# Adding layer 3's key mask: seeding the score banks from ScalarE instead of a TensorE product

**Profiler page.** One profiled execution on the slowest core, in us unless ns is written; L12 is line 12 of the kernel. 1 busy time (PEld: TensorE's weight loads), 2 busy tenths in 40 slices (PEclk: granted clock), 3 DMA queues, 4 the chain that ended last, 5 costly groups with the idle time before them and its releaser, 6 DMA issues. The chain is left out here.

```text
span 1176.1 us, 23888 instructions
## 1 busy us (share of the span) xinstructions
PE 1058.7 (90%) x7426; PEld 764.0 (65%) x7426; DVE 902.1 (77%) x2320; ACT 571.4 (49%) x1236; POOL 638.8 (54%) x952
## 2 busy tenths in 40 slices
PE   6999887888998889999999997999999999999643
PEld 4666564555666679767677766779866666665413
DVE  3999966999997668677788876667667777777395
ACT  2555533555554335355555543235345555554564
POOL 2555553433254745288766778735146767776203
PEclk8999997999998899999999999999999999999865
DMA  7997020000000136300000000026200000000002
GB/s 198 386 400 294 1 83 1 1 2 2 4 27 24 35 83 172 114 23 21 20 21 20 26 19 30 28 63 169 67 13 19 19 21 19 18 6 1 1 0 71
DMA packets 71555, 74.16 MB, mean 63 GB/s; under 512 B 9866, under 2 KB 57492, under 8 KB 71316
## 3 DMA queue, kind: packets, MB, share of 16 engines
q1 hardware_dynamic: 65300, 60.13, 16.0%
q0 software_dynamic: 6144, 12.64, 3.7%
HBM read 26.97 MB, written 45.78 MB: 62 GB/s over the span
## 5 line engine op out<-in xcount | busy, mean ns | idle before, releaser
L1302 DVE TENSOR_REDUCE nmax<-S 128x16 f32<-128x1024 f32 (+1 forms) x128 | 139.3, 1088 | 83.9 <-PE S L2031 80.8
L785 POOL TENSOR_TENSOR arena<-arena,zinv 128x1024 f32<-128x1024 f32 (+1 forms) x96 | 154.9, 1613 | 65.0 <-DVE zinv L1394 64.3
L2031 PEld LDWEIGHTS OX<-arena,pT 128*128 128x128 f32 x1280 | 151.0, 192 | 45.4 <-issue 44.8
L2031 PE MATMUL OX<-arena,pT 128*128 128x128 f32 x1280 | 165.7, 281 | 5.6 <-ACT pT L1080 5.6
L2031 PE MATMUL S<-arena,xT 128*128 128x512 f32 (+1 forms) x320 | 160.2, 599 | 1.1 <-ACT arena L1050 0.8
L1080 ACT ACTIVATE pT<-PT 128x512 f32<-128x512 f32 x224 | 123.7, 596 | 59.0 <-PE PT L2254 58.5
L753 POOL TENSOR_TENSOR inverse<-moments,eps 128x2 f32<-128x2 f32 (+1 forms) x111 | 21.7, 195 | 210.4 <-DVE moments L1355 151.8
L1360 DVE TENSOR_TENSOR arena<-S,nmax 128x1024 f32<-128x1024 f32 (+1 forms) x128 | 136.0, 1062 | 0.0
L1009 ACT ACTIVATE arena<-arena 128x1024 f32<-128x1024 f32 (+1 forms) x128 | 120.9, 945 | 19.1 <-DVE arena L1360 18.0
L2254 PE MATMUL PT<-ident,arena 128*128 128x128 f32 x896 | 126.0, 282 | 3.9 <-POOL arena L785 3.3
L2254 PEld LDWEIGHTS PT<-ident,arena 128*128 128x128 f32 x896 | 102.6, 144 | 35.3 <-POOL arena L785 18.4
(11 more groups left out here) (379 smaller groups left out, 2374.2 us busy)
## 6 DMA issues: line engine op xcount, KB each, us to landing
x_sorted<-q_in SPq DMA_DIRECT2D x37, 387.0 KB, 5.0
y_sorted<-q_in SPq DMA_DIRECT2D x37, 384.0 KB, 4.8
arena<-x_sorted SPq DMA_DIRECT2D x62, 129.0 KB, 2.4
y_sorted<-arena SPq DMA_DIRECT2D x62, 128.0 KB, 2.1
x<-in_x SPq DMA_DIRECT2D x4, 512.0 KB, 7.4
out<-x SPq DMA_DIRECT2D x8, 256.0 KB, 2.3
moe_flat<-y_sorted,pos POOLq DMA_INDIRECT x96, 2.6
moe_flat<-in_L_gate_up_T SPq DMA_DIRECT2D x1, 1280.0 KB, 6.8
```

The source lines that it names most:

```text
L785: pool.tensor_tensor(pr, pr, z, ALU.mult).then_inc(s.probs_done, 1)
L1302: dve.tensor_reduce(nmax[:, p, 0:H], S[p][:, 0:W].rearrange("p (h k) -> p h k", h=H), AX.X, ALU.max, negate=True).then_inc(s.max_done, 1)
L2031: return pe.matmul(out, lhsT, rhs, start=start, stop=stop)
```

**Starting point.**

| | us |
|---|---|
| median of 3 runs | 1173.68 |
| the runs | 1173.45, 1173.68, 1176.41 |
| span of the profiled execution | 1176.1 |
| TensorE busy | 1058.7 (90%) |
| VectorE busy | 902.1 (77%) |
| GpSimd busy | 638.8 (54%) |
| ScalarE busy | 571.4 (49%) |
| mean granted TensorE clock, share of full speed | 0.951 |

**Task.**

```python
def _L3_xattn_ref(x, context, ln_gamma, ln_beta, Wq, Wkv, Wo, bo, mask):
    ...                                   # x is normalized to xn
    q = xn @ Wq
    kv = context @ Wkv
    k, v = jnp.split(kv, 2, axis=-1)      # 16 heads of 64
    dots = jnp.einsum('bhnd,bhmd->bhnm', q, k) * scale
    dots = jnp.where(mask, dots, -jnp.inf)
    attn = jax.nn.softmax(dots, axis=-1)
    out = jnp.einsum('bhnm,bhmd->bhnd', attn, v)
    return out @ Wo + bo
x = x + jnp.tanh(g_xattn[3]) * _L3_xattn_ref(_layernorm(x), ctx_768, ..., mask_1x1xSxS2_bk0)
```

**Patch.** From layer 3's third tile on, ScalarE writes the mask (copied from bfloat16 to fp32, broadcast over 16 heads) into the whole score buffer of the tile before the product runs, and the product accumulates onto it (`start=False`). TensorE's mask products stay for tiles 0 and 1 only. ScalarE does this in step t for tile t+3, between the exponential of tile t+1 and the copy of xT, as soon as VectorE has read the buffer's last scores (tile t+1). TensorE waits for that write in place of its wait on VectorE.

```diff
                         act.activation(pr, pr, ACT.Exp).then_inc(s.exp_done, 1)
                     n = t + 3
+                    if a.l == 3 and is_tile(n) and n >= 2:
+                        act.wait_ge(s.sub_done, a.tile0 + n - 1)
+                        act.activation(S[n % 2][:, :].rearrange("p (h k) -> p h k", h=16),
+                                       mask_add[:, n % 2, :].unsqueeze(1).to_broadcast([P, 16, KEYS]), ACT.Copy).then_inc(s.mask_made, 1)
                     if is_tile(n):
                         done(act, s.xT_done, a.tile0 + n)
...
+            def mm_onto(out, lhsT, rhs):
+                return pe.matmul(out, lhsT, rhs, start=False, stop=True, skip_group_check=True)
...
+                        seeded = a.l == 3 and n >= 2
                         pe.wait_ge(s.xT_evac, T + 1)
-                        done(pe, s.sub_done, T - 2)
+                        if seeded:
+                            pe.wait_ge(s.mask_made, 5 + n - 1)
+                        else:
+                            done(pe, s.sub_done, T - 2)
...
-                                ins = mm(o, xT[:, p, :], G[:, gs, cols].rearrange("p a c -> p (a c)"), stop=a.l != 3)
-                            if a.l == 3:
+                                keys = G[:, gs, cols].rearrange("p a c -> p (a c)")
+                                ins = mm_onto(o, xT[:, p, :], keys) if seeded else mm(o, xT[:, p, :], keys, stop=a.l != 3)
+                            if a.l == 3 and not seeded:
                                 ins = mm(o.rearrange("p (h k) -> p h k", h=8), ident_bf[:, :],
                                          mask_add[:, p, :].unsqueeze(1).to_broadcast([P, 8, KEYS]), start=False)
```

**Forecast.** Layer 3's attention was taken as bound by TensorE: 0.42 us off each of thirty tiles, 12.6 us, less up to 1 us in the opening, with ScalarE's write free, gave 1161.6 us, range 1159.5 to 1168.

**Effect.** Run time went down by 0.75%.

| | before | after |
|---|---|---|
| median of 12 runs, us | 1173.57 | 1164.14 |
| lowest and highest, us | 1171.49 to 1176.80 | 1161.83 to 1173.95 |
| ratio after / before | | 0.9925, 95% interval 0.9910 to 0.9941 |
| span of the profiled execution, us | 1176.1 | 1163.4 |

The change makes the kernel 0.75% faster, 9 us. The time lies 2.5 us above the 1161.6 us forecast and inside the range of 1159.5 to 1168.

What follows compares the result with a forecast made beforehand.

Steps and rivals of the forecast that it cites:

- TensorE bound the stage, and its queue shortened by 0.43 us a tile: Layer 3's attention: TensorE, busy all 186.00 us, loses two mask products, 0.42 us per tile, 12.6 us over thirty tiles.
- The write by ScalarE is free in the steady step: Layer 3, behind the exponential: one added 128x1024 write per tile, 1.05 us, fits ScalarE's 2.66 us idle, off the path.
- I take off up to 1 us: First one or two steps after the feed-forward layer: they wait for the softmax chain, not TensorE, reducing the gain.
- Neither closes: Layer 3's tiles: VectorE's wait for scores shrinks from 1.32 to 0.9 us, GpSimd's slack from 1.5 to about 1.1; both remain.
- The slack of GpSimd: Layer 3: probabilities leave GpSimd at 939.49, are turned from 941.02, 1.5 us later; forecast to become about 1.1.

**Why the prediction was right, and what it missed.**

- **TensorE bound the stage, and its queue shortened by 0.43 us a tile.** Right. With the mask products gone, the score block takes 1.72 us and no longer 2.15, and the steps to the next tile are 6.46 and 6.96 us in turn where they were 6.89 and 7.39. This is the main cause of the gain: 30 blocks, 12.9 us.
- **The write by ScalarE is free in the steady step.** Right. It takes 1.02 us (1.05 estimated) within an idle time of 2.66. With the mask written by ScalarE but overwritten and added again by TensorE, every step from the one to tile 4 on was that of the kernel before; with the mask left out altogether, the steady step was that of the kernel after. Neither the write beside TensorE's product into the other buffer nor the product onto written data has a price here.
- **"I take off up to 1 us" for the opening, where the first steps wait for the softmax chain.** Right in size when the clock holds: tile 2's 0.43 us is hidden by a wait for the softmax chain, and 0.28 us more is lost because the first seed stands ahead of two copies that TensorE waits for (with that seed moved behind them the stage took 205.78 us, in place of 206.06). I had given only the first reason. In one of seven profiled executions with the longer idle time of TensorE (1.49 us, before 0.69) the clock fell behind it and took another 1.7 us; that execution was the first profile after. The prediction priced no clock.
- **"Neither closes": VectorE and GpSimd stay off the path.** Right for VectorE, and for GpSimd this is the step that failed. The slack of GpSimd (probabilities ready 1.5 us before their use, then 1.1) was read from one steady step. In three steps GpSimd both gathers rows and rounds weights and needs 7.5 us and more a round. With a step of 7.14 us on average that used up its slack to 0.39 us but no further, as the trace of the kernel before shows (ready at 1033.45, used at 1033.84); with a step of 6.71 us it does not fit, and TensorE waits: 1.57 us lost. With the rounding moved by three steps the loss was gone from the changed kernel (206.06 to 204.49 us from the start of tile 0's score block to that of tile 31's), while the same move in the kernel before changed nothing (216.28 both times).

The sum, from the start of tile 0's block to the end of tile 31's: 12.9 - 0.43 - 0.28 - 1.57 = 10.6 us, and 10.65 in the repeated executions of the changed kernel (216.28 - 206.06 and tile 31's own 0.43); 9.0 in the one whose clock fell. The medians differ by 9.4 us in one set of runs and by 9.15 in another. The ratio of the first says 8.8 with an interval from 6.9 to 10.6, that of the second 9.7 with 6.7 to 12.6. So the whole time agrees with the sum, in the first set at the edge of what it can tell. What is left between 10.65 and 9.4 I can't assign: the stage begins up to 12.7 us earlier or later from one execution to the next, in code that no version touched. From tile 31's block to the end of the kernel the thirteen profiled executions took 94.5 to 96.6 us: 95.7 to 96.6 in the five whose clock fell within 12 us of that block's start, 94.5 to 95.5 in the other eight. So the steps gained are not paid back there, and about 1 us of the difference between two executions goes with that clock.

The forecast was a saving of 12.1 us (1173.68 to 1161.6) and the medians differ by 9.4. The time came inside the range because the range reached 6.4 us upwards, not because it had priced the rounds of GpSimd.

With the first seed behind the copies and the rounding three steps later, the stage takes 204.20 us from the start of tile 0's block to that of tile 31's, which is 28 times 0.43 less than before, and the kernel took 1163.09 us beside 1177.13 us of the kernel before (ratio 0.9874, 0.9853 to 0.9896), where the change alone took 1167.98 on the same chip (ratio 0.9918, 0.9893 to 0.9943). Of the 4.9 us between those two medians the stage accounts for 1.86; the rest is not assigned.

**What to carry to other kernels.**

When a saturated engine is relieved by x per step, look through every step of the others, not through a typical one: here the steps with the most work on a second engine became the ones that bound, and the trace of the kernel before already showed 0.39 us of slack there in place of 1.5. Work which was free in such a step, and can be done in a later one, should be moved in the same change. New work on an idle engine belongs behind whatever the bound engine waits for in the pipeline's opening as well, where the idle time it was meant for isn't there yet. And when whole times scatter by more than the effect, count from a mark inside the stage: here that turned a scatter of several us into one of 0.02 a step. Within the stage the opening alone differed from one execution to the next, so a single profile is too few there.

A seed by another engine also rests on a condition that has nothing to do with time. By the Trainium skill, page "PSUM — Partial Sum Buffer", section "The four PSUM rules", ScalarE's writes leave the accumulation bits alone: a product that does not start a group adds onto what ScalarE wrote where the element's bit is set, as it is after an earlier product wrote the element, and overwrites it where the start of a group has cleared the bit since. Here the products of tiles 0 and 1 write all of both buffers, and until the last scores no later product into them starts a group; no time here shows what happens without that.

**What the runs showed of the hardware.**

A ScalarE write of a broadcast bfloat16 mask into two PSUM banks (128x1024, fp32) took 1.02 us, as long as an exponential of that size in SBUF (1.05), and slowed nothing beside it: TensorE's product into the other buffer took the 1.72 us that the block has without any mask. In the steady step VectorE reads no scores while the write runs. The first write of the stage (868.03 to 869.04) is the one seen beside such reads of the other buffer, and they took 1.23 and 1.22 us, as at this place in the kernel before. An fp32 product onto data that ScalarE had written took as long as one that starts a group: 1.72 us for the block of two, in the changed kernel and in the one without the mask.

TensorE's granted clock fell from 1.00 to 0.50 behind 1.49 us without products in one execution of seven of the same opening, at a cost of about 1.7 us, and it was 1.00 again by 874.35 us, 4.4 us after the idle time's end. Behind the last scores it did the same more often: in the 12 us from the start of tile 31's block, in which TensorE twice idles for 1.0 us and several times for less, its mean was 0.86 in five of the thirteen profiled executions and 1.00 in eight, with the changed kernel on both sides. By the Trainium skill, page "TensorE: Matmul & The Clock Gate", section "What's actually happening", the gate looks at activity in a window that runs freely, not one that starts with the work; these executions, with the same idle time and different outcomes, agree with that.
